# Local attention's weighted values turned the other way round on the PE array, in an eight-core two-layer transformer kernel

### What is the reference?

```python
# layer 0, local attention (positions 1..511)
Q, K, V = split heads of (layernorm(x) @ in_w_loc.T + in_b_loc)   # H = 16, D = 8, WIN = 16
scores = where(|key - query| <= 16 and key >= 1, (Q * scale) . K, -1e30)
ctx    = softmax(scores) . V                                      # per head
local_out = ctx @ out_w_loc.T + out_b_loc
x = x + concat(global_out, local_out) + mixture(layernorm(x))     # 16 experts, hidden 512, top 4, exact gelu
# layer 1: causal attention (16 heads, 4 KV heads, rotary) + ternary feed-forward, both on layernorm(x)
```

### What does the change do?

In `weigh` the values (nine columns of a head) become the stationary operand and the probabilities move; four heads write to four 32-row strips of one bank, so that the result has heads and value columns on partitions and queries along the free dimension. `normalise` turns the 32x32 blocks of that bank on VectorE, takes the reciprocals of the sums, scales, and turns the blocks back. `context`, formerly one PE transpose, is now four matmuls against a constant that packs the eight value rows of four heads into 32 rows. The last tile holds 32 queries, and its units compute 32 instead of 96. On GpSimd the addition to `acc` now comes before the next expert's `low_w1`. Two of the warm-up matmuls write to the bank of `weigh`, and a further buffer is cleared.

```diff
@@ constants
+LAST = S - QT * (NQ - 1)
+        def queries(tile):
+            return QT if tile < NQ - 1 else LAST
+            g.memset(scaled[:, :], 0.0).then_inc(zeroed, 1)
@@ GpSimd
             for s in range(E + 1):
-                if s + 1 < E:
-                    low_w1(s + 1)
                 if s >= 3:
...
                     g.tensor_tensor(acc[:, :], acc[:, :], prod[:, (s - 2) % 2, :], ALU.add).then_inc(acc_done, 1)
+                if s + 1 < E:
+                    low_w1(s + 1)
@@ VectorE, normalise(u)
+                tile, half, n = u // 2, u % 2, queries(u // 2)
+                blocks = 2 * n // 32
                 dve.wait_ge(pv_full, u + 1)
-                pv = ps[0:QT, PV_BANK, 0:2 * GH * VW].rearrange("p (h d) -> p h d", d=VW)
-                link(v.reciprocal(rs[0:QT, 0:2 * GH], pv[:, :, HD]))
+                link(v.transpose(turned[:, 0:2 * n], bank(PV_BANK)[:, 0:2 * n]))
+                by_query = turned[:, 0:2 * n].rearrange("p (b r) -> p b r", r=32)
+                link(v.reciprocal(rs[:, 0:blocks], by_query[:, :, HD]))
+                link(v.tensor_tensor(scaled[:, 0:2 * n].rearrange("p (b r) -> p b r", r=32)[:, :, 0:HD], by_query[:, :, 0:HD],
+                                     rs[:, 0:blocks].unsqueeze(2).broadcast_to([P, blocks, HD]), ALU.mult))
                 if tile >= 2:
                     dve.wait_ge(e_full, tile - 1)
-                v.tensor_tensor(ctx_n[0:QT, tile % 2, 64 * half:64 * (half + 1)].rearrange("p (h d) -> p h d", d=HD),
-                                pv[:, :, 0:HD], rs[0:QT, 0:2 * GH].unsqueeze(2).broadcast_to([QT, 2 * GH, HD]),
-                                ALU.mult).then_inc(norm_done, 1)
+                v.transpose(ctx_w[:, tile % 2, 2 * n * half:2 * n * (half + 1)], scaled[:, 0:2 * n]).then_inc(norm_done, 1)
@@ PE, scores_t(u)
                 for a in range(2):
-                    mm(pair()[:, a, 0:GH * QT], identb, band_k[:, band(tile), :], start=True, stop=False)
+                    dst = pair()[:, a, 0:GH * n]
+                    mm(dst.rearrange("p (h q) -> p h q", h=GH), identb,
+                       band_k[:, band(tile), :].rearrange("p (h q) -> p h q", h=GH)[:, :, 0:n], start=True, stop=False)
                     for h in range(GH):
-                        ins = mm(pair()[:, a, h * QT:(h + 1) * QT], k_st[0:ROWS, GH * g + h, QT * tile:QT * tile + P],
-                                 q_st[0:ROWS, g, QT * tile:QT * (tile + 1)], start=False, stop=h == GH - 1)
+                        ins = mm(dst[:, h * n:(h + 1) * n], k_st[0:ROWS, GH * g + h, QT * tile:QT * tile + P],
+                                 q_st[0:ROWS, g, QT * tile:QT * tile + n], start=False, stop=h == GH - 1)
@@ PE, weigh(u)
                 for h in range(2 * GH):
-                    ins = mm(ps[0:QT, PV_BANK, h * VW:(h + 1) * VW], prob[:, u % 2, h * QT:(h + 1) * QT],
-                             vals[:, tile, (2 * GH * half + h) * VW:(2 * GH * half + h + 1) * VW], start=True, stop=True)
+                    row, at = 32 * (h % GH), h // GH * n
+                    ins = mm(ps[row:row + VW, PV_BANK, at:at + n],
+                             vals[:, tile, (2 * GH * half + h) * VW:(2 * GH * half + h + 1) * VW],
+                             prob[:, u % 2, h * n:(h + 1) * n], start=True, stop=True)
@@ PE, context(tile)
-                tr(bank(MISC)[:, 0:QT], ctx_n[0:QT, tile % 2, :], ident[0:QT, 0:QT]).then_inc(e_full, 1)
+                n = queries(tile)
+                for j in range(4):
+                    ins = mm(ps[32 * j:32 * (j + 1), MISC, 0:n], pack_rows, ctx_w[:, tile % 2, j * n:(j + 1) * n], start=True, stop=True)
+                ins.then_inc(e_full, 1)
```

More of the change, by code:

```diff
@@ L86 @@
 WTS1, N_WTS1 = spans(("wq", 4 * GW), ("wk", GW), ("wv", GW), ("wo", D), ("ffn", 2 * F))
-CF32, N_CF32 = spans(("ident", P), ("head_row", GH), ("shift_row", GH), ("head_mask", H), ("gather", GH * VW), ("iota", E),
+CF32, N_CF32 = spans(("ident", P), ("head_row", GH), ("shift_row", GH), ("head_mask", H), ("gather", GH * VW), ("pack", 32), ("iota", E),
                      ("pick", 2))
@@ L117, in build @@
         cf32 = sb("cf32", [P, N_CF32])
-        ident, head_row, shift_row, head_mask, gather, iota_e, pick = (
-            cf32[:, CF32[n]] for n in ("ident", "head_row", "shift_row", "head_mask", "gather", "iota", "pick"))
+        ident, head_row, shift_row, head_mask, gather, pack_rows, iota_e, pick = (
+            cf32[:, CF32[n]] for n in ("ident", "head_row", "shift_row", "head_mask", "gather", "pack", "iota", "pick"))
         turns = sb("turns", [P, N_ROPE])
@@ L186, in build @@
         ctx_n = sb("ctx_n", [P, 2, P])
+        turned, scaled = (sb(n, [P, 2 * QT]) for n in ("turned", "scaled"))
+        ctx_w = sb("ctx_w", [P, 2, 4 * QT])
         ctx_b = sb("ctx_b", [P, S])
@@ L284, in t_pair @@
             return ps[:, a:a + 2, :]
-        N_ZEROED = 13
+        N_ZEROED = 14
         @block.sync
@@ L434, in context @@
                 act.wait_ge(e_full, tile + 1)
-                n = min(QT, S - QT * tile)
+                n = queries(tile)
                 copy(ctx_b[:, QT * tile:QT * tile + n], bank(MISC)[:, 0:n]).then_inc(e_done, 1)
@@ L457, in _ @@
                         act.wait_ge(pv_full, u - 1)
-                    nc.scalar.activation(prob[:, u % 2, 0:2 * GH * QT].rearrange("p (a c) -> p a c", a=2),
-                                         pair()[:, :, 0:GH * QT], ACT.Exp, scale=SCALE).then_inc(exp_done, 1)
+                    n = queries(u // 2)
+                    nc.scalar.activation(prob[:, u % 2, 0:2 * GH * n].rearrange("p (a c) -> p a c", a=2),
+                                         pair()[:, :, 0:GH * n], ACT.Exp, scale=SCALE).then_inc(exp_done, 1)
                     bring_table(ACT.Gelu)
@@ L700, in maximum @@
             def maximum(u):
-                p = u % 2
+                p, n = u % 2, queries(u // 2)
                 dve.wait_ge(s_full, u + 1)
-                link(v.tensor_reduce(mx[0:QT, p, 0:2 * GH], pair()[0:QT, :, :].rearrange("p a (h k) -> p (a h) k", k=P),
+                link(v.tensor_reduce(mx[0:n, p, 0:2 * GH], pair()[0:n, :, :].rearrange("p a (h k) -> p (a h) k", k=P),
                                      AX.X, ALU.max, negate=True))
-                m = mx[0:QT, p, 0:2 * GH].rearrange("p (a h) -> p a h", a=2)
-                link(v.tensor_copy(nm[0:QT, p, :, SPLIT:SPLIT + GH].bitcast(F32R), m))
-                v.tensor_tensor(nm[0:QT, p, :, SPLIT + GH:ROWS], m, nm[0:QT, p, :, SPLIT:SPLIT + GH],
+                m = mx[0:n, p, 0:2 * GH].rearrange("p (a h) -> p a h", a=2)
+                link(v.tensor_copy(nm[0:n, p, :, SPLIT:SPLIT + GH].bitcast(F32R), m))
+                v.tensor_tensor(nm[0:n, p, :, SPLIT + GH:ROWS], m, nm[0:n, p, :, SPLIT:SPLIT + GH],
                                 ALU.subtract).then_inc(nm_ready, 1)
@@ L713, in shift_rows @@
                 dve.wait_ge(shiftT_full, u + 1)
-                v.tensor_copy(q_st[SPLIT:ROWS, 2 * half:2 * half + 2, QT * tile:QT * (tile + 1)],
-                              ps[SPLIT:ROWS, SHIFT_BANK, 0:2 * QT].rearrange("p (a q) -> p a q", a=2)
+                n = queries(tile)
+                v.tensor_copy(q_st[SPLIT:ROWS, 2 * half:2 * half + 2, QT * tile:QT * tile + n],
+                              ps[SPLIT:ROWS, SHIFT_BANK, 0:2 * n].rearrange("p (a q) -> p a q", a=2)
                               ).then_inc(shift_ready, 1)
             def normalise(u):
-                tile, half = u // 2, u % 2
+                tile, half, n = u // 2, u % 2, queries(u // 2)
+                blocks = 2 * n // 32
                 dve.wait_ge(pv_full, u + 1)
-                pv = ps[0:QT, PV_BANK, 0:2 * GH * VW].rearrange("p (h d) -> p h d", d=VW)
-                link(v.reciprocal(rs[0:QT, 0:2 * GH], pv[:, :, HD]))
+                link(v.transpose(turned[:, 0:2 * n], bank(PV_BANK)[:, 0:2 * n]))
[3 more added lines that the diff above has]
+                                     rs[:, 0:blocks].unsqueeze(2).broadcast_to([P, blocks, HD]), ALU.mult))
                 if tile >= 2:
                     dve.wait_ge(e_full, tile - 1)
-                v.tensor_tensor(ctx_n[0:QT, tile % 2, 64 * half:64 * (half + 1)].rearrange("p (h d) -> p h d", d=HD),
-                                pv[:, :, 0:HD], rs[0:QT, 0:2 * GH].unsqueeze(2).broadcast_to([QT, 2 * GH, HD]),
-                                ALU.mult).then_inc(norm_done, 1)
+                v.transpose(ctx_w[:, tile % 2, 2 * n * half:2 * n * (half + 1)], scaled[:, 0:2 * n]).then_inc(norm_done, 1)
             for s in range(E):
@@ L882, in _ @@
             for i in range(WARM_UP):
-                mm(bank(MISC)[:, 0:P], ones[:, :], ones[:, :], start=True, stop=True)
+                mm(bank(MISC if i >= 2 else PV_BANK)[:, i % 2 * P:(i % 2 + 1) * P], ones[:, :], ones[:, :], start=True, stop=True)
             pe.wait_ge(cf32_arrived, 16)
@@ L1015, in scores @@
                     pe.wait_ge(stack_dve, 2)
+                n = queries(tile)
```

(14 more changed lines are left out.)

### What does the profiler show before the change?

The page is one execution under the profiler, slowest core; times in us unless marked ns, Lnnn a source line. Parts: engine busy times, 40 slices in busy tenths (PEclk is TensorE's granted clock), DMA queues, the critical chain, the costliest instruction groups (busy, mean ns, idle before and its releaser), DMA issues.

```text
span 246.3 us, 3092 instructions; the slowest of 8 cores (241.4 to 246.3 us)
## 1 busy us (share of the span) xinstructions
PE 226.4 (92%) x1132; PEld 148.1 (60%) x1132; DVE 107.5 (44%) x256; ACT 132.7 (54%) x199; POOL 44.6 (18%) x48
## 2 busy tenths in 40 slices
PE   8599998799999999999999999999898697878993
PEld 8448666476666666767667666675387444433522
DVE  2996551714437234153251431501246886761101
ACT  5516674866685676867767668573501501314360
POOL 6232022022404314033041240423200000000000
PEclk9857999999999999999999999999999999995697
DMA  6990593022063120218202202010000000000000
GB/s 120 329 327 27 158 233 83 3 86 85 0 176 102 66 85 3 85 48 199 98 0 85 74 14 85 3 43 3 0 0 0 3 0 0 0 0 0 4 11 11
DMA packets 7203, 16.29 MB, mean 66 GB/s; under 512 B 899, under 2 KB 1924, under 8 KB 6676
## 3 DMA queue, kind: packets, MB, share of 16 engines
q1 hardware_dynamic: 6724, 15.50, 21.0%
q10 hardware_dynamic: 464, 0.60, 1.2%
HBM read 15.93 MB, written 0.16 MB: 65 GB/s over the span
## 4 chain that ended last, share of the span: by engine, by line
PE 82%; DVE 11%; issue 3%; DMA 1%; ACT 1%; ACTq 0%
PE ps L954 23%; PE ps L939 6%; PE ps L1055 6%; PE ps L941 6%; PE ps L940 6%; PE ps L1043 4%; PE ps L1210 3%; PE ps L1223 3%; PE ps L1173 3%; PE ps L1019 2%; PE ps L1020 2%; DVE mx L821 2%; PE ps L1041 2%; PE ps L1029 2%; DMA x_in<-in_x 1%
## 5 line engine op out<-in xcount | busy, mean ns | idle before, releaser
L954 PE MATMUL ps<-hid_f,w_f 128*128 128x512 f32 x128 | 66.6, 606 | 2.5 <-issue 2.3
L430 ACT ACTIVATE hid_f<-ps,cols 128x512 f32<-128x512 f32 x64 | 42.5, 678 | 36.4 <-PE ps L941 36.4
L939 PE MATMUL ps<-xh_t,w_l 128*128 128x512 f32 x64 | 44.4, 693 | 0.0
L356 POOL TENSOR_TENSOR w_l<-w_f,w_h 128x512 fp32r<-128x512 f32 x16 | 20.9, 1305 | 124.6 <-ACT w_h L381 124.6
L419 ACT ACT_TABLE_LOAD x26 | 33.4, 1283 | 0.5
L722 DVE RECIPROCAL rs<-ps 96x8 f32<-96x8 f32 x12 | 2.4, 204 | 56.5 <-PE ps L1055 56.5
L954 PEld LDWEIGHTS ps<-hid_f,w_f 128*128 128x128 f32 x128 | 21.4, 190 | 8.8 <-issue 6.2
L941 PE MATMUL ps<-xl_t,w_h 128*128 128x512 f32 x64 | 25.7, 402 | 0.0
L940 PE MATMUL ps<-xh_t,w_h 128*128 128x512 f32 x64 | 25.7, 401 | 0.0
L1055 PEld LDWEIGHTS ps<-vals,prob 128*96 128x96 f32 x192 | 18.2, 165 | 6.1 <-issue 6.1
L939 PEld LDWEIGHTS ps<-xh_t,w_l 128*128 128x128 f32 x64 | 12.4, 193 | 13.2 <-issue 12.2
(11 more groups left out here) (222 smaller groups left out, 321.0 us busy)
## 6 DMA issues: line engine op xcount, KB each, us to landing
w_f<-in_w SPq DMA_DIRECT2D x32, 256.0 KB, 3.0
gate_b<-gates_scratch SPq DMA_DIRECT2D x4, 1024.0 KB, 7.4
cb<-in_c_b SPq DMA_DIRECT2D x1, 960.0 KB, 11.1
wts<-in_wts SPq DMA_DIRECT2D x1, 672.0 KB
turns<-in_c_rope SPq DMA_DIRECT2D x1, 512.0 KB, 12.3
x_in<-in_x SPq DMA_DIRECT2D x1, 256.0 KB, 3.7
wt_loc<-in_wt_loc ACTq DMA_DIRECT2D x1, 256.0 KB, 6.2
wt_cls<-in_wt_cls SPq DMA_DIRECT2D x1, 256.0 KB, 8.2
```

What stands on the lines that cost most here:

```text
L356: g.tensor_tensor(w1_l[:, e % 2, :], w1_f[:, e % WBUF, :], w1_h[:, e % 2, :].bitcast(F32), ALU.subtract).then_inc(w1_ready, 1)
L430: ins = nc.scalar.activation(hid_f[:, u % RING, :], bank(H_BANK + u % 2), ACT.Gelu, bias=b1[:, u:u + 1])
L939: mm(dst, w1_l[:, s % 2, fs], xh_t[:, :], start=True, stop=False)
L954: mm(bank(Y_BANK), w2_f[:, s % WBUF, f * P:(f + 1) * P], hid_f[:, u % RING, :], start=f == 0, stop=f == FC - 1).then_inc(chunk_done, 1)
```

### What were the times without the change?

| what | value |
|---|---|
| time, median of 3 runs (lowest to highest) | 250.03 us (248.28 to 250.14) |
| the profiled execution's own time / span of its slowest core | 248.08 us / 246.3 us |
| busy share PE / PEld / ACT / DVE / POOL | 92% / 60% / 54% / 44% / 18% |
| share of the chain that ended last: PE / DVE / issue | 82% / 11% / 3% |
| mean granted TensorE clock, cores | 0.951 to 0.992 |

### What was predicted before the run?

PE was taken to bound the kernel between 50 and 170 us. Terms of 8.4 + 0.8 - 0.9 - 1.5 made a gain of about 7 us, hence 243.0 us, range 239.5 to 248.5 us.

### Faster or slower?

The changed kernel takes 242.3 us (median of 5 runs, 240.72 to 243.37), the kernel before 248.42 us (246.66 to 250.14) beside it.

What follows compares the result with a forecast made beforehand.

Steps and rivals of the forecast that it cites:

- PE sets the end in the attention slots: Between 50 and 170 us PE is busy nearly all the time, so PE time a unit gives up shortens the span.
- `weigh` saves 0.7 us a unit: In the attention units, `weigh` was to fall from 1.30 to 0.6 us, 8.4 us over 12 units.
- 0.6 was booked: Estimated time of the changed `weigh` per unit, in us, with a floor for each record.
- 0.2 to 0.3 us by columns: Time the changed `weigh` would need per unit by columns, before a floor for each record.
- the load of 96 stationary columns: In the old `weigh`, said to be what costs: 81 ns a record for nine moving columns.
- The last tile's 32 queries save 0.8 us: In the last tile, the narrower `scores_t` was to give about 0.8 us more.
- `context` costs 0.15 us more a tile: In `context`, one record becomes eight, an estimated 0.15 us more, 0.9 us over six tiles.
- VectorE takes back 0.15 us in each of ten slots: Longer `normalise` ahead of `maximum`, and PE reaching `scores` sooner, were to give back 1.5 us in ten slots.
- GpSimd's swap of the addition and the next expert's `low_w1` is off the path: On GpSimd, the swap was held to be off the path; no term was booked for it.
- 0.6 forecast: On VectorE, `normalise` was to grow from two short instructions to four, about 0.6 us more.

### Why was the prediction right in its number and wrong in part of its reasons?

The main cause: `weigh` fell from 1.30 to 0.44 us a unit because four heads run in four strips at once, and GpSimd's new order kept VectorE's chain from taking that back. With all heads in one strip the kernel is 1.6% slower than the kernel before; with GpSimd's old order put back it takes as long as before (ratio 0.998). GpSimd's new order alone, in the kernel before, shortened the attention slots by 1.6 us of the 6.3. With the old order, but GpSimd's addition cut to 8 columns, the whole gain was there (243.02 and 243.38 us): what costs is the time for which GpSimd's addition runs over VectorE's copy of the maxima. Neither part gives the result alone.

- *PE sets the end in the attention slots.* Right, with a limit. 6.32 us of the gain lie between the first and the last `weigh`, where PE is busy for 110.9 of 111 us before and 104.0 of 105 after. But 0.16 us a slot of that full share before hid a wait for VectorE, as the last step below shows.
- *`weigh` saves 0.7 us a unit.* Right, slightly low. From the `output` product ahead of it to `scores` behind it a slot without `context` shows 2.16 us before (101.88 to 104.04) and 1.39 after (100.64 to 102.03): 0.77 us. Before:

```profile
101.88 1.02 PE L954 MATMUL ps<-hid_f,w_f 128*128 128x512 f32 x2
...
104.04 0.40 PE L1019 MATMUL ps<-cb 96*96 96x512 bf16 x1
```

  and after:

```profile
100.64 1.02 PE L966 MATMUL ps<-hid_f,w_f 128*128 128x512 f32 x2
...
102.03 0.42 PE L1032 MATMUL ps<-cb 96*96 96x512 bf16 x1
```

  That products in different strips overlap had been read from layer 1's rows, and held; with one strip the sixteen records took 1.42 us. `weigh` itself took 0.44 us where 0.6 was booked. The "0.2 to 0.3 us by columns" was too low: four records of 96 columns in each strip, at the 0.86 ns a column of the full-width `output` products (0.88 us for 1,024), give 0.33. And the reason given for the old 1.30 us, the load of 96 stationary columns, is only half told: with nine columns loaded and 96 moving, one strip was no faster.
- *The last tile's 32 queries save 0.8 us.* Wrong, they cost about 0.5 us. `scores_t` fell from 1.11 to 0.98 us only, since its four weight loads of 128 columns stay and the columns that move were the smaller part. `scores` got slower, 1.24 us instead of 0.94. These are its rows in the narrow tile of the changed kernel:

```profile
139.22 0.38 PE L1032 MATMUL ps<-cb 96*32 96x512 bf16 x1
139.53 0.42 PE L1033 MATMUL ps<-k_st,q_st 96*32 96x512 f32 x1
...
140.46 0.40 PE L951 MATMUL ps<-xh_t,w_l 128*128 128x512 f32 x1
```

  and in a full tile:

```profile
128.84 0.42 PE L1032 MATMUL ps<-cb 96*96 96x512 bf16 x1
128.90 0.58 PE L1033 MATMUL ps<-k_st,q_st 96*96 96x512 f32 x1
```

  With 96 stationary columns the second product starts 0.06 us behind the first; with 32 columns 0.31 us behind. About 0.11 us of the 0.30 comes back ahead of `scores`, which there begins 0.33 us after the start of a full `weigh` instead of 0.44. The last two slots take 9.89 and 9.46 us against 9.57 and 9.07 for full tiles. That this comes from the narrow stationary operand is read from rows; no run restored 96 queries.
- *`context` costs 0.15 us more a tile, from eight records instead of one.* Wrong in size and in reason. From the last `hidden` product to `weigh`, a slot with `context` took 0.11 us more than one without before (1.20 and 1.09), 0.50 us more after (1.68 and 1.18): 0.39 us a tile, 2.3 us in six. With one packing product instead of four it stayed (1.67 us).
- *VectorE takes back 0.15 us in each of ten slots, and GpSimd's swap of the addition and the next expert's `low_w1` is off the path.* This is the step that failed most. The longer `normalise` itself had been sized about right: its four instructions take 1.27 us (111.76 to 113.03) where the two took 0.46 (114.33 to 114.79), 0.8 us more against 0.6 forecast, and leaving out its two turns changed nothing in an ordinary slot. But in the kernel before, the copy of the maxima waited for GpSimd's addition (0.65 instead of 0.17 us) and PE for the copy. The swap took that away: from the start of the last product of `hidden` to the `output` product behind the shifts it now takes 0.40 us instead of 0.56, a gain of 0.16 us a slot where a loss of 0.15 was forecast. And without it the loss would not have been 0.15 us a slot: with the old order most slots are 0.54 to 0.91 us longer than with the new one, so 0.4 to 0.75 us more is lost than in the kernel before. PE waited 5.5 us in eleven slots for the maxima, and from the first to the last `weigh` the kernel took 110.82 us, as before the change (110.66). The swap alone, in the kernel before, gave 1.62 us. The effects do not add: 1.6 us of the swap, nothing of the rest alone, 6.3 us together.

The forecast of 243.0 us, a gain of 7.0, came out near 242.3 because errors cancelled; that the number is right is partly luck. Better than forecast: VectorE's side, +0.16 instead of -0.15 us in ten slots, less 0.8 us of single waits, 2.3 us; and `weigh`, 0.07 us in twelve units, 0.8 us. Worse: the last tile, 0.5 us lost (its two slots are 0.7 us longer than full ones, 0.2 of it one of those waits) instead of 0.8 gained, 1.3 us; and `context`, 0.24 us in six tiles, 1.4 us. These terms would make the gain 7.4 us. The traces show 6.3 to the last `weigh` and about 0.8 behind it (80.2 and 79.3 us from there to the end, in the middle of the eight cores), 7.1 us.

The Trainium skill, page "SBUF — State Buffer", section "Who interferes with whom", says that VectorE's copies and casts in a mode with two ports contend with GpSimd, that whichever issues first has the shared ports for its whole instruction while the other waits, that a VectorE instruction with both inputs in SBUF contends with a GpSimd instruction that reads SBUF, and that `tensor_reduce` never contends on trn2. The rows agree, though they do not show which mode the cast ran in: the cast of 96 x 8 elements took 1.23 us behind GpSimd's addition, the multiplication of two SBUF tensors 1.19 us instead of 0.21, and the reduction over the maxima 1.18 us while GpSimd's subtraction ran over it, 1.17 to 1.22 us in all twelve units.

### What carries over to other kernels?

Look for a tiny VectorE instruction that takes several times its usual time and ends with a GpSimd instruction; what such an overlap costs depends on the room that PE's work leaves to hide it. Here the same order of GpSimd cost 1.6 us with the slow `weigh` and 6.5 us with the fast one. In this kernel the small products paid because they ran in different strips, not because their operand was short; with a single strip the gain was gone, and where the stationary operand was cut to 32 columns the products took longer. Before a saving on one engine is booked, place the other engines' chains on the new, shorter slot and see whether they still end in time.

### What did the runs show of the hardware that was not expected?

- Sixteen float32 records of 96 columns took 0.44 us over four strips and 1.42 us in one.
- Packing products in strips between full-width ones lengthened the stretch around them by 0.50 us, a full-width transpose by 0.11, and it made no difference whether one product was packed or four (1.67 and 1.68 us for the stretch).
- Read from rows and not isolated by a run: a product with 32 stationary columns did not start until 0.31 us after the one ahead of it, of 512 columns; with 96 stationary columns the trace has 0.06 us.
